# A graph network on one core: six dense groups instead of five in two propagations, the second table as plain sums kept on chip

**Trace summary.** How to read it: one execution, slowest core, us unless ns; L and a number is a source line. 1 busy time by engine, 2 the same in 40 slices (tenths; PEclk the granted TensorE clock), 3 DMA queues, 4 the chain that set the end, 5 groups by cost and what they waited for, 6 DMA issues and landing times.

```text
span 1164.0 us, 16331 instructions
## 1 busy us (share of the span) xinstructions
PE 935.3 (80%) x5312; PEld 669.9 (58%) x5312; DVE 588.9 (51%) x2196; ACT 260.1 (22%) x598; POOL 812.6 (70%) x858
## 2 busy tenths in 40 slices
PE   0567979999994699899999886788797669987776
PEld 0235756666662477677777654365565447665444
DVE  7675766676622233334333446866266636423332
ACT  4310020212011112223334362011310301111213
POOL 3777777777773777776666763777777777777771
PEclk9988999999997699999999899999999979999789
DMA  8536364644344344755643444333333463333341
GB/s 274 165 110 221 113 219 123 227 118 114 109 119 160 106 115 115 239 160 194 222 116 117 127 121 161 118 105 109 106 114 113 132 195 110 116 105 114 113 123 54
DMA packets 74383, 162.74 MB, mean 140 GB/s; under 512 B 15863, under 2 KB 44598, under 8 KB 73783
## 3 DMA queue, kind: packets, MB, share of 16 engines
q0 software_dynamic: 40320, 110.15, 32.4%
q1 hardware_dynamic: 33975, 51.49, 12.8%
HBM read 135.67 MB, written 25.91 MB: 139 GB/s over the span
## 4 chain that ended last, share of the span: by engine, by line
PE 56%; issue 9%; DVE 7%; ACT 3%; DMA 1%; DVEq 1%; SPq 0%; ACTq 0%
PE dense_ps L1637 21%; PE quad_ps L1403 7%; PE build_ps L1608 6%; PE window_ps L1416 3%; DVE sel L851 2%; PE ps_a L1496 2%; PE ps_c L1480 2%; PE ps_a L1446 2%; PE ps_c L1496 2%; PE ps_a L1480 2%; PE ps_c L1469 1%; PE ps_b L1496 1%; PE ps_b L1469 1%; PE ps_a L1506 1%; DMA part<-kept_parts 1%
## 5 line engine op out<-in xcount | busy, mean ns | idle before, releaser
L639 POOL DMA_INDIRECT rows<-table_messages,msg_idx x336 | 323.3, 962 | 124.9 <-issue 101.2
L1637 PE MATMUL dense_ps<-part,hid 128*128 128x256 f32 x1400 | 342.7, 391 | 17.0 <-issue 7.1
L639 POOL DMA_INDIRECT rows<-table_mid,src_idx x252 | 238.5, 946 | 107.3 <-issue 70.0
L1637 PEld LDWEIGHTS dense_ps<-part,hid 128*128 128x128 f32 x1400 | 269.4, 196 | 74.0 <-issue 27.6
L639 POOL DMA_INDIRECT rows<-table_hidden,src_idx x252 | 241.5, 958 | 90.5 <-issue 88.3
L1403 PE MATMUL quad_ps<-rows,sel 128*32 128x256 f32 x1680 | 143.2, 411 | 127.6 <-issue 106.0
L872 DVE TENSOR_TENSOR acc<-window_ps,acc 128x192 f32 x106 | 37.4, 353 | 343.1 <-PE window_ps L1416 336.9
L1009 DVE TENSOR_TENSOR part<-build_ps,part 128x300 f32 x252 | 117.1, 465 | 166.1 <-PE build_ps L1608 159.4
L1608 PE MATMUL build_ps<-keyed,lo_hot 128*128 128x300 f32 x504 | 177.7, 457 | 13.1 <-DVE part L1009 10.2
L1403 PEld LDWEIGHTS quad_ps<-rows,sel 128*32 128x32 f32 x1680 | 36.4, 110 | 184.5 <-issue 164.5
L1159 ACT ACTIVATE spread_rows<-quad_ps 128x256 f32<-128x256 f32 x106 | 40.7, 384 | 441.7 <-PE quad_ps L1403 422.0
(11 more groups left out here) (204 smaller groups left out, 844.7 us busy)
## 6 DMA issues: line engine op xcount, KB each, us to landing
kept_parts<-part SPq DMA_DIRECT2D x3, 3200.0 KB, 11.6
part<-kept_parts SPq DMA_DIRECT2D x15, 640.0 KB, 6.6
hid<-table_messages SPq DMA_DIRECT2D x2, 3072.0 KB
table_messages<-out_rows SPq DMA_DIRECT2D x23, 256.0 KB
rows<-table_messages,msg_idx POOLq DMA_INDIRECT x336
rows<-table_hidden,src_idx POOLq DMA_INDIRECT x252
rows<-table_mid,src_idx POOLq DMA_INDIRECT x252
nodes<-x SPq DMA_DIRECT2D x5, 640.0 KB, 7.6
```

Of the source, the lines that this page charges most:

```text
L639: pool.indirect_dma_start(rows[:, slot, s, :], None, table[p][:, :], bass.IndirectOffsetOnAxis(ap=index, axis=0))\
L1637: last = nc.tensor.matmul(dense_ps[:, k * WINDOW:(k + 1) * WINDOW], hid[:, c, k * P:(k + 1) * P], parts[own.place][:, c, :], start=(c == 0 ...
```

**Timings so far.**

- time, median of 3: 1175.21 us (1168.54 to 1177.21)
- time of the profiled execution: 1165.71 us, span 1164.0 us
- TensorE matmul busy: 935.3 us, 80%
- VectorE busy: 588.9 us, 51%
- ScalarE busy: 260.1 us, 22%
- GpSimd busy: 812.6 us, 70%
- mean granted TensorE clock: 0.943 of full speed
- DMA: 162.74 MB, mean 140 GB/s

**Reference program.**

```python
def _graph_conv(x, W, edge_src, edge_dst, edge_weight, n_nodes):
    support = x @ W
    msg = support[edge_src] * edge_weight[:, None]
    return jax.ops.segment_sum(msg, edge_dst, num_segments=n_nodes)
...
    h = _graph_conv(features, W1, edge_src, edge_dst, edge_weight, n)
    out = _graph_conv(h, W2, edge_src, edge_dst, edge_weight, n)
...
    S = feat[src]
    def edge_nn(x, W, b):
        h = jax.nn.relu(x @ W.T + b)
        return jax.nn.relu(h @ W.T + b)
    for r in range(W_rel.shape[0]):
        msgs = jnp.where((rel == r)[:, None], edge_nn(S, W_rel[r], b_rel[r]), msgs)
    agg = jax.ops.segment_sum(msgs, dst, num_segments=n_nodes)
    gates = agg @ W_ih.T + b_ih + b_hh
...
h = jnp.maximum(_layernorm(x, axis=-1), 0.0)
x = x + _L0_gnn_ref(h, edge_weight, L0_gnn_W1, L0_gnn_W2, src, dst)
h = jnp.maximum(_layernorm(x, axis=-1), 0.0)
x = x + _L1_gnn_ref(h, src, dst, edge_type_2, ...)
```

**Patch.** In the first two propagations 59 quads (236 tiles) are gathered and 156 tiles go to six dense groups: four of 25 tiles with a window of 224 destinations, two of 28 with 256. Four matrices are kept in HBM. The two weight matrices are multiplied by one another once at the start. The second table is then the plain sums, turned by a transpose of each chunk and copied into `front`, the place that held x, from where it is stored for the gathers and read by the group products with no load. x is loaded again into `back` for the residual. The first group product of the second propagation starts two quads before its first quad, in the order in which chunks are ready, and the last quad of the first propagation is placed behind four of its last chunks. Parts are cleared piece by piece as the product leaves them. The one-hots of eight gathered tiles are built by two broadcast instructions instead of eight.

```diff
-PASS_QUADS = (63, 63, 84)
-FIRST_BUILT = 252
+
+PASS_QUADS = (59, 59, 84)
+FIRST_BUILT = 236
 BUILT = COLS - FIRST_BUILT
-GROUP = 28
-GROUPS_BUILT = BUILT // GROUP
+SMALL, LARGE = 25, 28
+GROUP_TILES = (SMALL, SMALL, SMALL, SMALL, LARGE, LARGE)
+GROUP_WINDOW = (224, 224, 224, 224, 256, 256)
...
-BUILDS = (Building(0, 1, 9, 0, None, 0), Building(0, 10, 11, 1, None, 1), Building(0, 23, 9, 2, None, 0),
-          Building(0, 34, 9, 3, None, 1), Building(0, 45, 8, 4, None, 0),
-          Building(2, -4, 9, 3, 0, 1), Building(2, 5, 12, 4, 0, 0), Building(2, 23, 15, 3, 1, 1),
-          Building(2, 38, 14, 4, 1, 0))
+BUILDS = (Building(0, 1, 8, 0, None, 0), Building(0, 9, 9, 1, None, 1), Building(0, 18, 9, 2, None, 0),
+          Building(0, 27, 9, 3, None, 1), Building(0, 36, 9, 4, None, 0), Building(0, 45, 8, 5, None, 1),
+          Building(2, -4, 9, 4, 0, 1), Building(2, 5, 12, 5, 0, 0), Building(2, 23, 15, 4, 1, 1),
+          Building(2, 38, 14, 5, 1, 0))
...
-PRODUCTS = (Product(0, 10, 11, 0, 0), Product(0, 21, 11, 1, 1), Product(0, 32, 11, 0, 2), Product(0, 43, 10, 1, 3),
-            Product(0, 53, 10, 0, 4),
-            Product(1, 4, 9, 0, 4), Product(1, 13, 9, 1, 3), Product(1, 22, 9, 0, 2), Product(1, 31, 9, 1, 1),
-            Product(1, 40, 10, 0, 0),
-            Product(2, 6, 15, 1, 5), Product(2, 21, 15, 0, 6), Product(2, 41, 14, 1, 7), Product(2, 55, 14, 0, 8))
+PRODUCTS = (Product(0, 9, 9, 0, 0), Product(0, 18, 9, 1, 1), Product(0, 27, 9, 0, 2), Product(0, 36, 9, 1, 3),
+            Product(0, 45, 8, 0, 4), Product(0, 53, 6, 1, 5),
+            Product(1, -2, 6, 1, 5), Product(1, 4, 9, 0, 4), Product(1, 13, 9, 1, 3), Product(1, 22, 9, 0, 2),
+            Product(1, 31, 9, 1, 1), Product(1, 40, 8, 0, 0),
+            Product(2, 6, 15, 1, 6), Product(2, 21, 15, 0, 7), Product(2, 41, 14, 1, 8), Product(2, 55, 14, 0, 9))
 FIRST_SECOND = sum(product.prop == 0 for product in PRODUCTS)
 FIRST_THIRD = sum(product.prop < 2 for product in PRODUCTS)
 
 
-KEPT = (0, 1, 2)
-LOADS = {7: 6, 8: 7, 9: 8}
+KEPT = (0, 1, 2, 3)
+LOADS = {8: 7, 9: 8, 10: 9, 11: 10}
...
-STARTS = ({4 * c + 6: c for c in range(15)}, {4 * c + 6: c for c in range(15)}, {4 * c + 10: c for c in range(0, 18, 2)})
-STARTS[0].update({24: 16, 36: 17, 40: 18, 48: 19, 56: 20, 63: 21, 64: 15, 65: 22, 66: 23, 67: 24})
-STARTS[1].update({16: 24, 24: 22, 28: 23, 32: 20, 36: 21, 40: 18, 44: 19, 52: 17, 56: 16, 65: 15})
+BOTH = (14, 14, 21)
+
+STARTS = ({4 * c + 6: c for c in range(14)}, {4 * c + 6: c for c in range(14)}, {4 * c + 10: c for c in range(0, 18, 2)})
+STARTS[0].update({20: 15, 28: 16, 40: 17, 44: 18, 48: 19, 56: 20, 57: 21, 59: 22, 60: 23, 61: 24, 62: 14})
+STARTS[1].update({4: 24, 16: 23, 20: 22, 24: 21, 28: 20, 32: 19, 40: 18, 44: 17, 48: 16, 52: 15, 61: 14})
 STARTS[2].update({70: 22, 78: 18, 82: 19, 88: 20})
...
-LATE = 20
-LATE_PARTS = ((0, 15), (16, 21))
+NEEDS = ({14: 1, 15: 1, 16: 2, 17: 3, 18: 3, 19: 4, 20: 5, 21: 5, 22: 6, 23: 6, 24: 6},
+         {24: 7, 23: 8, 22: 8, 21: 9, 20: 9, 19: 10, 18: 11, 17: 11, 16: 12, 15: 12, 14: 12},
+         {18: 16, 20: 16, 22: 16})
+
+AHEAD_CHUNKS = 3
...
-        nodes = sb("nodes", [P, CHUNKS * D])
+
+
+        front = sb("front", [P, CHUNKS, D])
+        back = sb("back", [P, CHUNKS, D])
...
             def store_mid(n, c):
                 sp.wait_ge(rows_ready, n + 1)
-                sp.dma_start(table[1][c * P:c * P + rows_of(c), :], out_rows[0][0:rows_of(c), n % REL, :])\
-                    .then_inc(mid_stored[n % REL], 16)
-
-            def store_late(n, c):
-                sp.wait_ge(rows_ready, n + 1)
-                sp.dma_start(table[1][c * P:c * P + rows_of(c), :], hid[0:rows_of(c), c, :]).then_inc(late_stored, 16)
+                sp.dma_start(table[1][c * P:c * P + rows_of(c), :], front[0:rows_of(c), c, :]).then_inc(mid_stored, 16)
+
+            def load_nodes(by_parts=True):
+
+                if by_parts:
+                    sp.wait_ge(piece_applied, PIECES * FIRST_SECOND)
+                for g in (GROUPS - 1, *range(GROUPS - 1)):
+                    sp.dma_start(back[:, g * GC:(g + 1) * GC, :],
+                                 x.rearrange("(c p) f -> p c f", p=P)[:, g * GC:(g + 1) * GC, :])\
+                        .then_inc(nodes_in[g], 16)
...
             def build_block(p, b):
-                half = (FIRST_UNIT[p] + b) % 2
+                own = FIRST_UNIT[p] + b
+                half, column = own % 2, unit_column(p, b)
                 value = known if p == 2 else weight
-                for n in range(min(BLOCK, PASS_QUADS[p] * QUAD - b * BLOCK)):
-                    t = b * BLOCK + n
-                    last = nc.vector.tensor_scalar(sel[:, half * BLOCK + n, :], row_f[:, 0:SPAN], dst_off[:, t:t + 1],
-                                                   value[:, t:t + 1], ALU.is_equal, ALU.mult)
-                last.then_inc(sel_ready, 1)
-
-            def build_spread(p, u):
-                own, column = FIRST_UNIT[p] + u, unit_column(p, u)
-                nc.vector.tensor_scalar(spread[:, own % 2, :], row_f[:, 0:WIDE], spread_key[:, column:column + 1], None,
+                t, m = b * BLOCK, min(BLOCK, PASS_QUADS[p] * QUAD - b * BLOCK)
+                hot = sel[:, half * BLOCK:half * BLOCK + m, :]
+                nc.vector.tensor_tensor(hot, row_f[:, 0:SPAN].unsqueeze(1).to_broadcast([P, m, SPAN]),
+                                        dst_off[:, t:t + m].unsqueeze(2).to_broadcast([P, m, SPAN]), ALU.is_equal)\
+                    .then_inc(hot_ready, 1)
+                nc.vector.tensor_scalar(spread[:, half, :], row_f[:, 0:WIDE], spread_key[:, column:column + 1], None,
                                         ALU.is_equal).then_inc(spread_ready, 1)
+                dve.wait_ge(hot_ready, own + 1)
+                nc.vector.tensor_tensor(hot, hot, value[:, t:t + m].unsqueeze(2).to_broadcast([P, m, SPAN]), ALU.mult)\
+                    .then_inc(sel_ready, 1)
...
+            def copy_weights():
+
+                act.wait_ge(weights_turned, 1)
+                nc.scalar.activation(gate_i[0][:, :, :], ps_b[0][:, :].rearrange("p (k n) -> p k n", k=K), ACT.Copy)\
+                    .then_inc(weights_copied, 1)
+                act.wait_ge(weights_joined, 1)
+                nc.scalar.activation(w_prop[0][:, :, :], ps_c[0][:, :].rearrange("p (k n) -> p k n", k=K), ACT.Copy)\
+                    .then_inc(both_ready, 1)
+
             def mid_rows(n, c):
-                if n >= REL:
-                    act.wait_ge(mid_stored[n % REL], 16 * (n // REL))
+                if n == 0:
+                    act.wait_ge(group_scaled, sum(SHARES))
                 act.wait_ge(dense_done, n + 1)
-                nc.scalar.activation(out_rows[0][0:rows_of(c), n % REL, :], ps_a[0][0:rows_of(c), 0:D], ACT.Copy)\
-                    .then_inc(rows_ready, 1)
-
-            def late_mid_rows(n, c):
-                act.wait_ge(dense_done, n + 1)
-                act.wait_ge(group_applied, FIRST_SECOND)
-                nc.scalar.activation(hid[0:rows_of(c), c, :], mid_bank(n)[0:rows_of(c), 0:D], ACT.Copy)\
+                nc.scalar.activation(front[0:rows_of(c), c, :], mid_bank(n)[0:rows_of(c), 0:D], ACT.Copy)\
                     .then_inc(rows_ready, 1)
...
-            def apply_mid(n, c, bank, copied_rows):
-
-                pe.wait_ge(rows_ready, copied_rows)
+            def join_weights():
+
                 pe.wait_ge(rel_bias_ready, 1)
                 for k in range(K):
-                    last = nc.tensor.matmul(bank[0:rows_of(c), 0:D], acc[:, k, c * P:c * P + rows_of(c)],
-                                            w_prop[0][:, k, :], start=(k == 0), stop=(k == K - 1))
+                    for i in range(K):
+                        last = nc.tensor.transpose(ps_b[0][:, k * D + i * P:k * D + (i + 1) * P],
+                                                   w_prop[0][:, i, k * P:(k + 1) * P], identity[:, :])
+                last.then_inc(weights_turned, 1)
+                pe.wait_ge(weights_copied, 1)
+                for i in range(K):
+                    for k in range(K):
+                        last = nc.tensor.matmul(ps_c[0][:, i * D:(i + 1) * D], gate_i[0][:, k, i * P:(i + 1) * P],
+                                                w_prop[1][:, k, :], start=(k == 0), stop=(k == K - 1))
+                last.then_inc(weights_joined, 1)
+
+            def turn_mid(n, c):
+
+                pe.wait_ge(both_ready, 1)
+                if n >= 3:
+                    pe.wait_ge(rows_ready, n - 2)
+                m = rows_of(c)
+                for k in range(K):
+                    last = nc.tensor.transpose(mid_bank(n)[0:m, k * P:(k + 1) * P], acc[:, k, c * P:c * P + m],
+                                               identity[:, :])
                 last.then_inc(dense_done, 1)
...
-                    last = nc.tensor.matmul(ps_a[v][0:m, 0:D], acc[:, k, c * P:c * P + m], w_prop[1][:, k, :],
```

(69 more changed lines are left out.)

219 lines of the change are left out of this document (113 added, 106 removed).

**Forecast.** The prediction took GpSimd's gathers to pace the first propagation and TensorE to be nearly full in the second, both engines close to the limit. Its terms, 14 + 20 + 3 + 6 = 43 us, gave 1132 us, range 1112 to 1158.

**After the run.** Run time went down by 3.0%.

| | before | after |
|---|---|---|
| time, median | 1173.64 us | 1136.74 us |
| ratio (95% interval) | 1 | 0.9699 (0.9665 to 0.9734) |
| time of the profiled execution, span | 1165.71, 1164.0 us | 1131.56, 1129.7 us |
| mean granted TensorE clock | 0.943 | 0.959 |

What follows compares the result with a forecast made beforehand.

Steps and rivals of the forecast that it cites:

- The first propagation is paced by gathers and becomes TensorE's: First propagation: GpSimd's gathers pace it, then TensorE's grown work becomes the limit, so 14 us of 20 are gained.
- the gap's term: Between the first and second streams of gathers: the gap shortens by some 3 us, from shorter last chunks.
- TensorE's work in the first propagation grows by 9 us: First propagation: more tiles and a sixth group outweigh cheaper chunks and fewer gathered tiles on TensorE, by about 9 us.
- 20 us in the second stream: Second propagation: 16 gathers fewer, work moved into the gap and no table load give 20 us, though TensorE's work grows.
- the gap being filled: Between the first two streams: a third of the first product fills the 17.6 us where it waited.
- Lighter one-hots and less traffic beside GpSimd are worth 6 us: VectorE: eight one-hots become two instructions; not the limit, but shorter waits and less traffic give some 6 us.
- The shorter waits: VectorE's one-hots in two instructions: shorter waits, counted together with less traffic beside GpSimd as some 6 us.
- Slower by stalls on the new waits in strict order: TensorE stalls on chunk copies, reloaded x and four kept parts: about 1195 us; chance 0.05 slower by over 1%.

**Why the prediction's total held while its terms did not.**

The forecast was 1132 us, 43 us less than the 1175.21 us measured before, in a range of 1112 to 1158. Measured were 1136.74 us, a ratio of 0.9699 (0.9665 to 0.9734), about 35 us. The direction, the range and the main mechanism (fewer gathers, and TensorE relieved in the second stream) held; the terms behind the sum were off, partly against one another. That the total came within 5 us of the measured time is in part luck.

**The main cause.** Two things make the gain. First, 32 gathers fewer at 1.27 us: with the old division into five groups and 63 quads in the changed kernel, the ratio is 0.9857 and the two streams of gathers are 37.5 us longer; net of what TensorE's lag takes back, the six groups are worth about 18 us of the 35. Second, the place of the group products in the second propagation: with five groups and the products placed as before the change, the second stream took 328.0 us and the kernel 0.9967 of the time before; with the products begun two quads before the first and spread evenly, 316.6 us and 0.9857, some 13 us. Each of these two figures is uncertain by some 4 or 5 us. Everything else (plain sums on chip, joined weights, reloaded x, lighter one-hots) adds some 4 us (0.9967). The plain sums kept on chip let a product start before a table has been loaded again; whether the reloaded table could have been read as early was not tried.

**"The first propagation is paced by gathers and becomes TensorE's": half right.** It was said that of 20 us in the first stream 14 remain and that the gap behind it shortens by 3, 17 us in all. The stream itself kept its pace (1.26 us a gather before, 1.27 after) to the end and gave 18.8 us (317.1 to 298.3 us), and with 40% of the group products left out it stayed at 298.4 us. TensorE's limit came out later: the gap between the streams grew from 17.6 to 25.4 us, and fell to 11.2 us when the products were thinned. The slots let GpSimd run four quads ahead, so TensorE's lag is paid where the next stream waits for the last chunk. The two together gave 11 us, not 17. The step that failed is the sign of the gap's term: cheaper chunks were counted and the sixth group product, packed into the last quads, was not. With five groups in the changed kernel the gap was 15.0 us.

**"TensorE's work in the first propagation grows by 9 us": too much.** A transpose of a chunk costs 0.44 us (11.0 us for 25) where the product cost 1.15 (28.8 us), a saving of 18 and not 13 us; the six group products took 129.0 us, 6 to 7 us more than five at 0.49 us, not 12. From the first gather of the first stream to the first of the second, TensorE was busy 279.8 us and before 281.7, with 7 us of the next propagation's work in it.

**"20 us in the second stream": too little, and for another reason.** It gave 28.8 us. TensorE was rightly named as its limit: in the kernel before with 40% of the group products left out the stream shrank from 328.1 to 313.8 us. But this was no limit of the sum of its work. TensorE was busy 4.42 of the first 20 us of the propagation, at a granted clock of 0.50, and 116.73 of 120 us in its middle, where GpSimd waited 19.6 us for it. Spreading the same products took the wait out; how much of that is the higher clock at the start was not separated. Then adding a sixth one, narrower windows and 16 tiles fewer kept the pace of 1.27 us. The prediction saw only the gap being filled; that alone is worth under some 5 us, since with the first group product begun in the first quad the changed kernel took the same time within the intervals (0.9691 against 0.9699).

**"Lighter one-hots and less traffic beside GpSimd are worth 6 us": open in sum, and wrong on the traffic.** VectorE lost 86 us of busy time and the third stream, which the change otherwise leaves alone, became 3.3 us longer, not shorter: the new form of instruction costs GpSimd time, as shown below. With eight instructions again in the changed kernel that stream took 424.7 us against 428.8. The shorter waits may be there: from the first gather of the second stream to the first of the third the kernel with eight instructions took 327.0 us against 321.7, in one profile of each. The ratio of the whole kernel is 0.9719 with eight instructions and 0.9699 with two, so the lighter one-hots are worth 2 us, uncertain by some 5 either way.

**Slower by stalls on the new waits in strict order: did not come.** GpSimd's waits for TensorE fell from 24.7 to 9.1 us in all.

**What to carry to other kernels.**

A queue that runs ahead by a fixed number of slots hides a slower engine until the next barrier: price the slower engine's finish at the barrier, and look for bulky work in the last steps before it that could go elsewhere (here that was not tried). Where two engines are both near their limit, look at stretches and not at the sum: an engine idle at a stage's start and full in its middle can be relieved by moving work forward, and some 13 of the 35 us were had in that way without removing a single gather. Busy time taken off an engine that seldom holds up another brings little: some 90 us less on VectorE moved the kernel by 2 us, uncertain by some 5, and its new instructions cost another engine 3 to 4 us.

**What the runs showed of the hardware.**

GpSimd's gathers can be held up by single VectorE instructions that run as they begin. In the third stream of the changed kernel (a piece of its timeline: start, us):

```profile
815.11 0.95 POOL L648 DMA_INDIRECT rows<-table_messages,msg_idx  x1 [0.30 <-issue]
815.96 0.42 DVE L871 TENSOR_TENSOR sel<-row_f,dst_off 128x256 f32<-128x256 f32 x1
...
816.30 0.26 DVE L874 TENSOR_SCALAR spread<-row_f,spread_key 128x96 f32<-128x96 f32 x1
816.36 1.35 POOL L648 DMA_INDIRECT rows<-table_messages,msg_idx  x1 [0.30 <-issue]
...
816.48 0.42 DVE L877 TENSOR_TENSOR sel<-sel,known 128x256 f32<-128x256 f32 x1
```

The first gather shown took 0.95 us, as most do. The second took 1.35 us, longer by 0.40 us: one tensor_tensor of 0.42 us was ending as it began and the other, of 0.42 us too, began 0.12 us after it. Of the 336 gathers of this stream 30 had one of the two new one-hot instructions running in their first 0.1 us: they took 1.07 us on average and 13 of them 1.0 us or more. With eight instructions for the one-hots (tensor_scalar, one tensor from SBUF) 63 gathers had one of them there, and they took 0.95 us, none of them 1.0 us or more. The second stream shows it most plainly: with the two new instructions 24 of its 236 gathers had one running in their first 0.1 us and took 1.02 us on average, 11 of them 1.0 us or more, and not one of the other 212 did; with eight instructions none of the 236 took 1.0 us.

All gathers of the third stream took 326.8 us in the changed kernel and 323.3 us in the other, and the stream was 4.1 us shorter. The third stream of every kernel profiled agrees: with the eight instructions it took 424.7, 425.4 and 425.5 us, with the two 427.1 to 428.8 us in five profiles. Other VectorE instructions have gathers of 1.0 us and more beside them in the third stream of all three kernels, among them the kernel before: there ten gathers beside the addition of `b_all` to `nodes`, a tensor_tensor with both inputs in SBUF, took 1.07 us on average and up to 1.41 us, and 49 beside the tensor_scalar that writes `keyed` took 1.0 us on average.

The Trainium skill, page "SBUF — State Buffer", section "Who interferes with whom", says that a VectorE instruction with two SBUF inputs contends with a GpSimd instruction that reads SBUF. The trace agrees with that if the gather's reading of its indices counts as such a read; the same section also takes it that tensor_tensor leaves the making of descriptors alone, by inference, and here the measurement decides otherwise for gathers. That the read of indices is the point of contention is argued, not shown.
